# Two tiles' minors, one on VectorE and one on GpSimd, with the activation tables asked for ahead

**Profiler page.** How to read it: one execution, slowest core, us unless ns; L and a number is a source line. 1 busy time by engine, 2 the same in 40 slices (tenths; PEclk the granted TensorE clock), 3 DMA queues, 4 the chain that set the end, 5 groups by cost and what they waited for, 6 DMA issues and landing times.

```text
span 712.1 us, 11278 instructions
## 1 busy us (share of the span) xinstructions
PE 607.6 (85%) x4367; PEld 445.9 (63%) x4367; DVE 396.5 (56%) x946; ACT 224.6 (32%) x492; POOL 166.0 (23%) x245
## 2 busy tenths in 40 slices
PE   7989778899999996588888798898869888899776
PEld 4677655446666675266567787787637666566465
DVE  0367644111112225677565566854667777888866
ACT  1153232122222201256442224424312251544432
POOL 4010114500000017754342042302202102332410
PEclk9999867999999999588889999998958999999899
DMA  9892023311111113940000000000000000000001
GB/s 300 286 418 103 1 95 128 127 50 44 45 45 46 44 38 86 303 139 0 2 1 1 0 3 2 2 2 2 1 0 1 0 1 0 2 1 1 0 12 35
DMA packets 29765, 42.17 MB, mean 59 GB/s; under 512 B 6913, under 2 KB 24209, under 8 KB 28562
## 3 DMA queue, kind: packets, MB, share of 16 engines
q1 hardware_dynamic: 28178, 37.26, 15.5%
q0 software_dynamic: 1536, 4.20, 1.8%
HBM read 33.30 MB, written 8.14 MB: 58 GB/s over the span
## 4 chain that ended last, share of the span: by engine, by line
PE 54%; DVE 25%; POOL 8%; issue 6%; ACT 6%; DMA 1%; SPq 0%; DVEq 0%; ACTq 0%; POOLq 0%
PE ps L1041 10%; PE ps L1062 5%; PE ps L1663 3%; PE ps L603 3%; DVE arena L1703 3%; PE ps L766 2%; PE ps L2105 2%; POOL x_slots L1222 2%; PE ps L1836 2%; POOL arena L2160 2%; PE ps L537 2%; PE ps L1007 2%; POOL rstd L392 2%; PE ps L489 2%; DVE stat L379 2%
## 5 line engine op out<-in xcount | busy, mean ns | idle before, releaser
L389 POOL TENSOR_TENSOR rstd<-meanvar,eps 128x1 f32<-128x1 f32 x64 | 12.1, 189 | 271.9 <-DVE meanvar L384 271.9
L1041 PE MATMUL ps<-experts,xT 128*128 x160 | 72.2, 594 | 2.4 <-ACT xT L1103 2.4
L1192 DVE TENSOR_TENSOR on<-on,ps 128x512 f32<-128x512 f32 x20 | 13.7, 687 | 76.3 <-ACT on L1109 76.3
L1041 PEld LDWEIGHTS ps<-experts,xT 128*128 128x128 f32 x160 | 30.2, 190 | 32.7 <-issue 31.8
L1232 POOL DMA_INDIRECT experts<-y_slots,slot_out x16 | 15.6, 975 | 132.1 <-DMA y_slots<-y 127.8
L435 ACT COPY xT<-ps 128x256 f32<-128x256 f32 x48 | 16.0, 375 | 95.2 <-PE ps L430 95.0
L1109 ACT ACTIVATE on<-ps 128x512 f32<-128x512 f32 x20 | 11.9, 597 | 87.7 <-PE ps L1041 87.7
L1062 PE MATMUL ps<-experts,oT 128*128 x160 | 38.0, 381 | 1.0 <-DVE y L1199 1.0
L392 POOL TENSOR_TENSOR rstd<-rstd,half_power 128x1 f32<-128x1 f32 x64 | 35.8, 560 | 5.0
L398 DVE TENSOR_SCALAR xn<-h,meanvar,rstd 128x256 f32<-128x256 f32 x56 | 30.7, 581 | 8.2 <-POOL rstd L392 7.9
L489 PE MATMUL ps<-w_ident,arena 128*128 128x128 f32 x192 | 28.7, 309 | 5.4 <-ACT arena L463 5.3
(11 more groups left out here) (280 smaller groups left out, 1341.8 us busy)
## 6 DMA issues: line engine op xcount, KB each, us to landing
experts<-in_moe_up SPq DMA_DIRECT2D x8, 1024.0 KB, 14.4
experts<-in_moe_down SPq DMA_DIRECT2D x8, 512.0 KB, 15.5
x_slots<-padded SPq DMA_DIRECT2D x1, 2560.0 KB, 10.0
arena<-x_slots SPq DMA_DIRECT2D x20, 128.0 KB, 2.2
y_slots<-y SPq DMA_DIRECT2D x20, 128.0 KB, 1.7
experts<-in_q_w SPq DMA_DIRECT2D x2, 1024.0 KB, 6.0
arena<-in_patches SPq DMA_DIRECT2D x3, 512.0 KB, 6.9
arena<-in_patches SPq DMA_DIRECT2D x1, 1536.0 KB, 10.8
```

Of the source, the lines that this page charges most:

```text
L1041: mm = pe.matmul(ps[half_of(g), 4 + 2 * (i % 2) + side, 0:FF], xgT[:, i % 2, c, half_of(g)], by_expert[:, owners[i * SIDES + g], at:at + F ...
```

**Timings so far.**

| what | value |
|---|---|
| median of 3 runs | 716.88 us |
| the profiled execution, its own time | 713.91 us |
| its span in the profile | 712.1 us |
| TensorE (PE) busy | 607.6 us, 85% |
| VectorE (DVE) busy | 396.5 us, 56% |
| ScalarE (ACT) busy | 224.6 us, 32% |
| GpSimd (POOL) busy | 166.0 us, 23% |
| mean granted TensorE clock | 0.919 |
| chain that ended last, shares | PE 54%, DVE 25%, POOL 8%, issue 6%, ACT 6% |
| `L1448` POOL, the products for the minors | 8.8 us in 8, 1096 ns each |
| `L1454` POOL, the subtractions | 8.4 us in 24, 380 ns each |
| `L1362` ACT, table loads for Sqrt | 4, 1283 ns each |
| `L1351` ACT, table loads for Exp | 4, 1283 ns each |
| `L1403` DVE, the squares | 6.1 us in 8, 767 ns each |

**Computes.**

```python
_PAIRS = [(0, 1), (0, 2), (0, 3), (1, 2), (1, 3), (2, 3)]
def exterior(p1, p2):
    parts = [p1[..., i] * p2[..., j] - p1[..., j] * p2[..., i] for i, j in _PAIRS]
    L = jnp.stack(parts, axis=-1)
    n = jnp.maximum(jnp.linalg.norm(L, axis=-1, keepdims=True), 1e-12)
    return L / n
q1 = (x @ W1_q.T).reshape(B, T, H, 4)
q2 = (x @ W2_q.T).reshape(B, T, H, 4)
L_q = exterior(q1, q2)
...
scores = jnp.einsum('bqhc,bkhc->bhqk', L_q, JL_k) * _SCALE
scores = jnp.where(causal, scores, -jnp.inf)
attn = jax.nn.softmax(scores, axis=-1)
v = (x @ W_v.T + b_v).reshape(B, T, H, d_head)
out = jnp.einsum('bhqk,bkhd->bqhd', attn, v).reshape(B, T, D)
return out @ W_out.T + b_out
```

**Modification.** The minors of lane 0 are computed by VectorE and those of lane 1 by GpSimd, with one function that both call. Before, the last subtraction of each lane raised a semaphore of its own (`minors`); now VectorE waits on its own counter for lane 0, and on GpSimd's counter, which grows by four a step, for lane 1. ScalarE gets two one-column activations in each step that has a next pair: a Sqrt behind the copies of the projections, and an Exp behind the square roots. Their outputs are not read.

```diff
@@ scalar @@
                     for l in lanes(nxt):
                         act.wait_ge(t["qk_psum"], t.done(nxt, l))
                         nc.scalar.copy(flat[:, l], bank(l, 1)[:, 0:D]).then_inc(e["qk"], 1)
+                    if nxt is not None:
+                        nc.scalar.activation(spare_act[:, 0:1], one[:, 0:1], ACT.Sqrt)
                     yield
...
                     for l in lanes(nxt):
                         act.wait_ge(e["clamped"], done(nxt, l))
                         nc.scalar.activation(norms[:, l], norms[:, l], ACT.Sqrt).then_inc(e["scale"], 1)
+                    if nxt is not None:
+                        nc.scalar.activation(spare_act[:, 1:2], one[:, 0:1], ACT.Exp)
                     yield
@@ new, for both engines @@
+            chained = [4 * (i + 1) for i in range(STEPS)]
+
+            def minors(eng, chain, i, l, unit):
+
+                eng.wait_ge(e["qk"], done(i, l))
+                p = flat[:, l].rearrange("p (s h c) -> p s h c", s=2, c=4)
+                chain.link(unit.tensor_tensor(outer[:, l], spread(p[:, 0], 3, 4), spread(p[:, 1], 2, 4), ALU.mult))
+                o = outer[:, l]
+                at = 0
+                for r in range(3):
+                    ins = unit.tensor_tensor(lines[:, l, :, at:at + 3 - r], o[:, :, r, r + 1:4], o[:, :, r + 1:4, r],
+                                             ALU.subtract)
+                    at += 3 - r
+                    n = chain.add(ins)
+                return n
@@ vector @@
                     for l in lanes(nxt):
-                        dve.wait_ge(e["minors"], done(nxt, l))
+                        if l == 0:
+                            first.wait(minors(dve, first, nxt, l, nc.vector))
+                        else:
+                            dve.wait_ge(own_pool.sem, chained[nxt])
                         first.link(nc.vector.tensor_tensor(squares[:, l], lines[:, l], lines[:, l], ALU.mult))
@@ gpsimd @@
-                    for l in range(LANES):
-                        pool.wait_ge(e["qk"], done(i, l))
-                        p = flat[:, l].rearrange("p (s h c) -> p s h c", s=2, c=4)
-                        chain.link(nc.gpsimd.tensor_tensor(outer[:, l], spread(p[:, 0], 3, 4), spread(p[:, 1], 2, 4),
-                                                           ALU.mult))
...
-                        ins.then_inc(e["minors"], 1)
+                    assert minors(pool, chain, i, 1, nc.gpsimd) == chained[i]
                     for l in range(LANES):
                         block_keys(pool, t, i, l, 1, "kbd_hi")
```

More of the change, by code:

```diff
@@ L1277, in lines_stage @@
             room = Shared(room_sems, ROOMS.index("lines"))
-            e = {k: sem("line_" + k) for k in ("qk", "norm", "minors", "clamped", "scale", "lines",
+            e = {k: sem("line_" + k) for k in ("qk", "norm", "clamped", "scale", "lines",
                                                "lT_psum", "kT")}
```

**Effect.** Change in run time: -0.86%.

The changed kernel took 709.2 us, the median of 12 runs (701.75 to 711.93), against 714.69 us for 12 runs of the kernel before (712.23 to 721.84). The ratio is 0.9914, 95% interval 0.9888 to 0.9940: by it the kernel became 6.2 us, or 0.9%, faster; the medians are 5.5 us apart. A ratio leaves out runs over 1.5% above the fastest of their kernel and is not the quotient of the medians. The profiled execution has a span of 708.3 us.

The account below looks back on a forecast made before the run. The prediction took the lines stage to be bound by GpSimd doing both tiles' minors in turn, leaving TensorE idle. Gains of 4.4 + 1.2 + 1.5 + 1.3 = 8.4 us gave 708.5 us, range 704.5 to 713.5.

Parts of the forecast that it names:

- The likeliest outcome named: Whole kernel: faster by over 1%, chance 0.58, against 0.38 for within 1% and 0.04 for slower.
- What bounds the kernel there: Lines stage: GpSimd does both tiles in turn, VectorE's chain and normalising start late, and TensorE idles 2.54 us.
- The first and second step: Lines stage: 1.5 us gained in the first step, about 1.2 in the one after the gathers, where copies come late.
- The third step: Lines stage, one of two full steps: tile by tile, normalising ends near 331.0 instead of 333.3, gaining 2.2 us.
- The fourth step: Lines stage, the other of two full steps: the same gain of 2.2 us from normalising ending sooner.
- The last load: Last step of the lines stage: the exponential's table load behind the scores goes from there, saving 1.28 us.
- The way to the other side: Lines stage: new VectorE operations held up 0.9 us each; a step loses 3.7, gains 2.2; kernel near 721 us.
- Little behind it absorbs the gain: Behind the lines stage: little there absorbs the summed gain of 8.4 us.

Follow-up runs that it names:

- run 61: Not a label but a count: the kernel before, unchanged, was run 61 times and spread from 709.6 to 721.9 us.

**Why the prediction was right in its mechanism and too large in its sum.**

**The main cause.** The stage with the minors (the lines stage) became shorter because VectorE computes one tile's minors itself, starts its chain for the next pair's norms earlier and is at the normalising sooner, which TensorE waits for. In the stage's third step normalising starts 7.92 us behind TensorE's projections instead of 9.13, and TensorE's idle time there fell from 2.54 to 1.33 us. The stage went from 87.74 to 81.75 us, 5.99 less; the timed kernels differ by 6.2 us (ratio 0.9914, 0.9888 to 0.9940), or 5.5 by their medians. Executions of the same code differ by 1.84 us over the first three steps, but the changed kernel's three steps were 3.74 us shorter than the old one's in each of two pairs of executions. The split without the early loads shortened the stage by 4.10 us, the early loads without the split by 1.92, which is within that spread. With either alone the timed kernel did not move beyond its interval (0.9994 and 0.9984); why only both together show in the time is not settled.

**The forecast time: near, in part by luck.** The forecast was 708.5 us in a range of 704.5 to 713.5; 709.2 was measured. But it was counted down from 716.88 us, the median of three runs, and over twelve runs the kernel before took 714.69. From there the forecast gain of 8.4 us gives 706.3. The starting point was 2.2 us too high and the gain over 2 us too large, and the two nearly cancel. The likeliest outcome named, faster by over 1%, was missed: it was 0.9%.

**What bounds the kernel there: right.** The claim was that the wait for GpSimd's two tiles, one after the other, reaches TensorE through VectorE. VectorE's idle time before the squares fell from 22.9 to 4.7 us, while 7.8 us of waiting for the copies now stands ahead of its own multiplies, 12.5 in all, and the stage became shorter. VectorE's four new operations were put at 1.3 us and took 0.69 + 0.64 us where nothing held them up. With the minors of both tiles on VectorE and none on GpSimd, the stage took 78.28 us and the ratio was 0.9903, so it is the slow, late engine that cost, and no parallel work is needed to gain.

**The first and second step: the sizes were met, the second by luck.** The forecast was 1.5 and 1.2 us; the traces have 1.11 and 1.27 from one step's projections, or the stage's first transposes, to the next. In the first step TensorE's transposes of the lines came 1.51 us sooner behind the projections, and 0.4 of it was lost again behind them. In the second normalising came only 0.70 us sooner (9.29 us behind the projections before, 8.59 after). Much of the rest is TensorE's clock: its eight output matmuls took 1.99 us in the step, at the higher clock, and 3.56 before. In another pair of executions, the two kernels with a delay at the end of the stage, the same step gained 2.3 us.

**The third step: the size was wrong.** The forecast was 2.2 us for each of the two full steps, the third and the fourth, on the ground that GpSimd's tile would be ready near 5.4 us behind the projections. The third step gained 1.36 us. GpSimd still had its four small operations for the next norms ahead of the minors. The statistics for them came 0.5 us later relative to the projections, and beside VectorE's multiply the first of the small operations took 0.69 us, where it took 0.19 before. GpSimd's multiply so began 4.4 us behind the projections instead of the 3.1 that the forecast implies. With the four operations moved behind the minors, normalising came 0.81 us sooner. The order on an engine's queue was read as fixed in time, when it moves with what feeds it.

**The fourth step: right. The last load: wrong.** In the fourth step, where GpSimd has no such operations, normalising came 2.03 us sooner (7.12 us behind the projections instead of 9.15), near the forecast 2.2. The last load, the exponential's table load behind the last scores, was to bring another 1.28. From the fourth step's projections to the stage's end the gain is 2.25 us, so next to nothing came on top. That load was not on the path: with the dummy activations alone the exponential started 1.28 us sooner behind the scores, and TensorE turned the probabilities 1.04 us behind the next stage's transposes, exactly as before. Those transposes wait for VectorE. That an engine waits 2.8 us and then loads a table does not say that anything waits for that engine.

**The way to the other side: it occurs, but is small.** The fear was that VectorE's new operations would each be held up by GpSimd, 0.9 us a time and 3.7 us a step. They are where the multiplies meet: three subtractions took 1.91 us instead of 0.64 in the fourth step. That is 1.3 us, once in a step, and not 3.7; and the squares, which had waited for GpSimd's second multiply (1.23 us), now take 0.36, so most of it is paid back. By the Trainium skill, SBUF — State Buffer, section "Who interferes with whom", a VectorE instruction with two SBUF inputs contends with a GpSimd instruction that reads SBUF for a port pair that is locked exclusively, and the order of issue decides which of them waits. The trace agrees: the first subtraction starts at 341.50 and ends at 342.61, 0.2 us behind the end of GpSimd's multiply at 342.42.

**Little behind it absorbs the gain: not shown in single executions.** In the profiled execution the stretch behind the stage grew by 2.3 us (348.10 to 350.44). TensorE's clock fell there at the start of the memory stage (mean granted clock 0.84 instead of 1.00 in the window of 21 us). With the split alone the stretch grew by 4.3 us, all that the stage had gained. Delays that compute nothing, put at the end of the stage, moved the end by more or less than their own length: 1.3 us cost 4.9 in the kernel before, and 3.9 us cost about 2 in the changed one, the latter with overlapping intervals. That the clock's drops depend on where the work lies in time fits this; it is not shown which shift brings on which drop. It is also open how much of the timed 6.2 us a different alignment would have left.

**What to carry to other kernels.**

When an engine waits for a slower one, look first at what stands ahead in the slow engine's queue, and whether the waiting engine could do the whole piece itself; a split comes after that. A table load is worth moving only where the instruction behind it is itself waited for: check the successor's releaser, not the load's position. Below a per cent, read the gain in the stage from its own landmarks as well as from the total, since TensorE's clock can hide the gain elsewhere, as it did here with the split alone (4.1 us in the stage, none in the time). And take a second trace of the same code before believing a difference of a microsecond or two.

**What the runs showed of the hardware.**

- A GpSimd operation of 128x1 beside a VectorE multiply of 128x512 took 0.69 us instead of 0.19: being small is no protection.
- A 128x512 f32 multiply takes 0.68 us on VectorE and 1.11 on GpSimd.
- A table load took 1.283 us in each of its eight places. In the kernel before the load at 322.26 ended at 323.54, and the exponential stood there at 323.56. The Trainium skill, ScalarE: Activation LUTs, section "What ACT_TABLE_LOAD costs", has the same 1283 ns and adds a drain to about 2.66 us for a switch; no such second part can be seen here, so the measurement decides.
- One stretch of the memory stage takes one of two lengths with identical work. From its transposes at 549.24 us to those at 595.50 us (times of the kernel before) it took 46.0 to 46.3 us in four of the eight traces and 49.2 in the other four, those with the granted clock at 0.84 in the window from 541 to 562 us. The kernel before, run 61 times, spread from 709.6 to 721.9 us.
